# A three-layer transformer kernel on 8 cores: the attention openings in another order, low parts of weights on VectorE, and a QR tail that prepares the first layer

### Which function is being tuned?

```python
U, _ = qr(P)                          # P 288 x 64
R = expm(skew(silu(cond) @ W.T + b))  # 64 x 64 per batch
z = x @ U; x = x + (z @ R - z) @ U.T
for layer in (0, 1, 2):
    sh, sc, g, sh2, sc2, g2 = split(silu(cond) @ w_ada + b_ada, 6)
    h = ln(x) * (1 + sc) + sh
    q, k, v = h @ w_qkv + b_qkv
    if layer == 1: q, k = ln(q) * qn_g + qn_b, ln(k) * kn_g + kn_b
    x = x + g * (softmax(q @ k.T / sqrt(18)) @ v @ w_proj + b_proj)
    h = ln(x) * (1 + sc2) + sh2
    # layer 0: 4 experts, the best 2 of each token; layers 1 and 2: one MLP
    x = x + g2 * (gelu(h @ w1 + b1) @ w2 + b2)
```

### What does the change do?

- **QR step.** DVE's chain computes half = -0.5 lead + nrm/2, denom = max(lead, 0) + half, a masked column, signed and step, with constants in the instruction where a scalar was read from memory. It has one instruction more, and ACT one more square root (`half_nrm`).
- **Products of z.** Two of them are issued at a time, one in each half of PE's columns. So there are 6 steps of them instead of 12.
- **QR tail.** The fillers are gone. The eight last products are four pairs in eight PSUM banks, one of a pair in each half of the rows. DVE adds in that order and has the statistics of layer 0 among the adds; ACT makes the high weights of layer 0 and the deviations here. Class `Norm` holds these tensors.
- **Orders of the openings** in `Plan`, one for each layer. Layer 0: the projections of group 0 as q0, k0, q1, k1 (tiles), six values and two projections among the maxima, and the last two values behind them, where six values were in the opening (four among the maxima) and two in the main loop. Layer 1: one value ahead of the variance and one ahead of the spreads, four among the maxima. Layer 2: both first groups of projections, then five values, then the maxima with group 2 and one value.
- **Low parts of the weights** are all DVE's, and POOL keeps its memsets and the low parts of q and k. DVE makes the first piece and the bias rows ahead of the opening's tasks, and the second after the first xlow.
- **ACT** (layers 1 and 2) has the deviations after the first piece of high weights, and all three pieces ahead of the opening. In layer 0 it issues the copies of the first keys (three DMAs after each of the first four values), and SP only those of the queries.

```diff
+class Norm:
+    def __init__(self, nc, ctx, tag):
+        sb = lambda n, s, dt=F32: ctx.enter_context(nc.sbuf_tensor(tag + n, s, dt))
+        self.WH = sb("WH", [P, 2, NQKV], F32R)
...
+    def split(self, act, raw, i):
+        cols = PIECES[i]
+        act.activation(self.WH[:, :, cols], raw[:, 0:2, cols], ACT.Copy)
+        return act.activation(self.W8[:, cols], raw[:, 2, cols], ACT.Copy)
+    def deviation(self, act, eps, t):
+        return act.activation(self.std[:, t], self.mv[:, t, 1], ACT.Sqrt, bias=eps)
...
-        Z_AT = tuple(range(43, 55))
+        Z_AT = tuple(range(43, 49))
...
+                act.activation(half_nrm[:, s:s + 1], psG[0:RD, s % 2, 0:1], ACT.Sqrt, scale=0.25)
                 act.activation(nrm[:, s:s + 1], psG[0:RD, s % 2, 0:1], ACT.Sqrt).then_inc(n_ok, 1)
...
+            act.wait_ge(wqkv_in, 16)
+            for i in range(3):
+                norm0.split(act, room[:, 0:FT * NQKV].rearrange("p (f n) -> p f n", f=FT), i)
+            for c in range(CPB):
+                act.wait_ge(mv_ok, c + 1)
+                norm0.deviation(act, k["eps"][:, 0:1], slice(c * TPC, (c + 1) * TPC)).then_inc(std_ok, 1)
...
-            SELF = 5
+            SELF = 6
             for s in range(RD):
                 before, lead = s * SELF, psA[0:RD, 0:1]
                 dve.wait_ge(row_a, s + 1)
                 if s < LAST:
-                    dve.tensor_scalar(minus, lead, -1.0, None, ALU.mult).then_inc(dv, 1)
+                    dve.scalar_tensor_tensor(out=half, in0=lead, scalar=-0.5, in1=half_nrm[:, s:s + 1],
+                                             op0=ALU.mult, op1=ALU.add).then_inc(dv, 1)
+                    dve.scalar_tensor_tensor(out=masked, in0=lead, scalar=0.0, in1=A[:, s:s + 1],
+                                             op0=ALU.is_ge, op1=ALU.mult).then_inc(dv, 1)
+                    dve.wait_ge(dv, before + 1)
+                    dve.scalar_tensor_tensor(out=denom, in0=lead, scalar=0.0, in1=half, op0=ALU.max, op1=ALU.add).then_inc(dv, 1)
+                    dve.wait_ge(tn_ok, s + 1)
+                    dve.wait_ge(dv, before + 2)
+                    dve.scalar_tensor_tensor(out=signed, in0=masked, scalar=-2.0, in1=along[:, s:s + 1],
+                                             op0=ALU.mult, op1=ALU.add).then_inc(dv, 1)
                 dve.tensor_scalar(signs[:, s:s + 1], lead, 0.0, -2.0, ALU.is_ge, ALU.mult).then_inc(dv, 1)
                 if s == LAST:
                     break
-                dve.wait_ge(dv, before + 1)
-                dve.scalar_tensor_tensor(out=denom, in0=lead, scalar=minus, in1=nrm[:, s:s + 1], op0=ALU.max, op1=ALU.add).then_inc(dv, 1)
                 dve.wait_ge(dv, before + 3)
                 dve.reciprocal(inverse, denom).then_inc(dv, 1)
-                dve.wait_ge(tn_ok, s + 1)
-                dve.scalar_tensor_tensor(out=signed, in0=signs[:, s:s + 1], scalar=A[:, s:s + 1], in1=along[:, s:s + 1],
-                                         op0=ALU.mult, op1=ALU.add).then_inc(dv, 1)
-                dve.wait_ge(dv, before + 5)
-                dve.tensor_tensor(step, signed, inverse, ALU.mult).then_inc(xs, 1)
+                dve.wait_ge(dv, before + 6)
+                dve.scalar_tensor_tensor(out=step, in0=signed, scalar=0.5, in1=inverse, op0=ALU.mult, op1=ALU.mult).then_inc(xs, 1)
...
-            for t in range(TILES):
-                dve.wait_ge(tail_mm, 4 + t)
-                dve.tensor_tensor(x[:, t, :], x[:, t, :], last[t % 5][:, 0:C], ALU.add).then_inc(xo, 1)
+            for c in range(CPB):
+                for t in range(2):
+                    dve.wait_ge(tail_mm, 4 + 2 * c + t)
+                    for side in range(2):
+                        at, use = TPC * c + 2 * side + t, 2 * (2 * c + t) + side
+                        dve.tensor_tensor(x[:, at, :], x[:, at, :], last[use][:, 0:C], ALU.add).then_inc(xo, 1)
+                for at in range(TPC * c, TPC * (c + 1)):
+                    dve.wait_ge(xo, TPC * (c + 1))
+                    r = dve.bn_stats(norm0.stats[:, at, :], x[:, at, :])
+                r.then_inc(stat_ok, 1)
+                dve.wait_ge(stat_ok, c + 1)
+                for at in range(TPC * c, TPC * (c + 1)):
+                    r = dve.bn_aggr(norm0.mv[:, at, :], norm0.stats[:, at, :])
+                r.then_inc(mv_ok, 1)
...
-                    m = pe.matmul(psZ[0:RD, 0:ZW], Pn[:, a, :], xT[:, a, c * ZW:(c + 1) * ZW], start=(a == 0), stop=(a == 2))
+                    for side in range(2):
+                        at = (2 * c + side) * ZW
+                        m = pe.matmul(psZ[RD * side:RD * (side + 1), 0:ZW], Pn[:, a, :], xT[:, a, at:at + ZW], start=(a == 0), stop=(a == 2))
...
-            for t in range(TILES):
-                if t >= 5:
-                    pe.wait_ge(xo, t - 4)
-                pe.matmul(last[t % 5][:, 0:C], zT[:, t * P:(t + 1) * P], W2[:, :], start=True, stop=True).then_inc(tail_mm, 1)
+            for t in range(TILES // 2):
+                for side in range(2):
+                    rows_z = slice(RD * side, RD * (side + 1))
+                    m = pe.matmul(last[2 * t + side][:, 0:C], zT[rows_z, t * P:(t + 1) * P], W2[rows_z, :], start=True, stop=True)
+                m.then_inc(tail_mm, 1)
...
-        ahead = 6
+        ahead = 6 if norm else TPB
         if norm:
-            opening += [("bcen", 0, 0)] + p[0][:cut] + values[0:2] + p[0][cut:cut + 1] + values[2:3]
-            opening += p[0][cut + 1:cut + 2] + values[3:4] + p[0][cut + 2:]
-            opening += self.merge(self.maxima(0), p[1][:cut]) + values[4:ahead] + p[1][cut:cut + 2]
+            opening += [("bcen", 0, 0)] + p[0][0:cut:2] + p[0][1:cut:2] + values[0:1] + p[0][cut:cut + 2] + values[1:2] + p[0][cut + 2:]
+            opening += self.merge(self.maxima(0), self.merge(p[1][:cut], values[2:ahead])) + p[1][cut:cut + 2]
         elif self.few:
-            ahead = TPB
-            opening += p[0] + values[:4] + p[1] + values[4:] + self.merge(self.maxima(0), p[2] + p[3])
+            opening += p[0] + p[1] + values[:5] + self.merge(self.maxima(0), p[2] + values[5:6]) + values[6:] + p[3]
         else:
-            opening += p[0] + self.merge(self.maxima(0), values[:4]) + values[4:ahead]
+            opening += p[0][0::2] + p[0][1::2] + self.merge(self.maxima(0), values[:6] + p[1][:2]) + values[6:]
...
-                    at = start - 1 if i < 2 else start + 2 * (i - 2)
+                    if i < 2:
+                        continue
+                    at = start + 2 * (i - 2)
...
-                rows(0)
+                if prepared:
+                    stack_free(sp, 0)
+                    stack_queries(sp, 0)
+                else:
+                    rows(0)
...
-            low_weights(pool, w_lo, 0)
-            low_weights(pool, w_lo, 1, 3)
...
-            act.wait_ge(wqkv_in, 16 * (l + 1))
-            split_weights(0)
-            split_weights(1)
-            for c in range(CPB):
-                deviation(c)
-            act.wait_ge(small, SMALL)
+            if not prepared:
+                act.wait_ge(wqkv_in, 16 * (l + 1))
+                split_weights(0)
+                for c in range(CPB):
+                    deviation(c)
+                split_weights(1)
+                split_weights(2)
             for a, task in enumerate(plan.opening):
                 if a == CPB * (FT + 1):
-                    split_weights(2)
+                    act.wait_ge(small, SMALL)
                 part(task)
+                if prepared and task[0] == "v" and task[2] < 4:
+                    stack_free(act, 0)
+                    stack_keys(act, 0, (task[2],))
...
+                if not prepared:
+                    dve.wait_ge(std_ok, c + 1)
+                    dve.reciprocal(rstd[:, at], std[:, at]).then_inc(rstd_ok, 1)
+                    dve.wait_ge(rstd_ok, c + 1)
...
-            for c in range(CPB):
-                statistics(c)
-            dve.wait_ge(small, SMALL)
+            if not prepared:
+                for c in range(CPB):
+                    statistics(c)
             for c in range(CPB):
                 normalise(c)
+            low_weights(dve, w_lo, 0)
+            bias_rows()
             for a, task in enumerate(plan.opening):
                 if a == CPB * (FT + 1) + int(norm):
                     low_weights(dve, wv_lo, 2)
-                    bias_rows()
                 serve(task)
+                if task[0:3] == ("xlow", 0, 0):
+                    low_weights(dve, w_lo, 1, 3)
```

87 lines of the change are left out of this document (44 added, 43 removed).

### What did one profiled run look like?

How to read it: one execution, slowest core, us unless ns; L and a number is a source line. 1 busy time by engine, 2 the same in 40 slices (tenths; PEclk the granted TensorE clock), 3 DMA queues, 4 the chain that set the end, 5 groups by cost and what they waited for, 6 DMA issues and landing times. The chain is left out here.

```text
span 1419.1 us, 19963 instructions; the slowest of 8 cores (1408.6 to 1419.1 us)
## 1 busy us (share of the span) xinstructions
PE 1196.2 (84%) x7391; PEld 783.0 (55%) x7391; DVE 828.5 (58%) x1912; ACT 634.4 (45%) x945; POOL 257.4 (18%) x183
## 2 busy tenths in 40 slices
PE   5997789898896789798997779999999659878985
PEld 3454653444334679697997645444443348755445
DVE  6886857676843563737335564757577082463723
ACT  3332526565673233232333434656666524344562
POOL 1000500001002161406001211001010021067122
PEclk9999989999998687787898877989999879989797
DMA  7730010220203221200000020202020201012220
GB/s 175 169 102 1 16 48 24 58 52 8 56 1 109 97 75 71 88 1 0 1 0 2 0 58 7 54 2 53 8 52 9 86 31 68 1 29 61 57 98 9
DMA packets 20932, 65.26 MB, mean 46 GB/s; under 512 B 6952, under 2 KB 11032, under 8 KB 18916
## 3 DMA queue, kind: packets, MB, share of 16 engines
q1 hardware_dynamic: 18532, 60.45, 15.2%
q0 software_dynamic: 2304, 3.54, 1.1%
HBM read 42.55 MB, written 0.33 MB: 30 GB/s over the span
## 5 line engine op out<-in xcount | busy, mean ns | idle before, releaser
L1048 DVE TENSOR_REDUCE a_stats<-a_psM 128x1 f32<-128x512 f32 x520 | 330.4, 684 | 118.0 <-PE a_psM L1175 91.7
L913 ACT ACTIVATE a_shared<-a_psS 128x1024 f32<-128x1024 f32 (+1 forms) x320 | 284.9, 938 | 178.4 <-PE a_psS L1201 177.2
L1690 DVE TENSOR_TENSOR g_gl<-g_g,g_gh 128x512 fp32r<-128x512 f32 (+1 forms) x99 | 79.3, 803 | 200.2 <-ACT g_g L1658 196.3
L1175 PE MATMUL a_psM<-a_kh,a_qz 64*128 64x512 f32 x469 | 171.6, 489 | 15.4 <-DVE a_stats L1048 4.1
L1215 PE MATMUL a_psO<-a_shared,a_v 128*32 128x512 f32 (+1 forms) x1280 | 166.5, 594 | 0.8 <-ACT a_shared L913 0.7
L1201 PE MATMUL a_psS<-a_qr,a_kr 55*128 55x512 f32 (+1 forms) x640 | 152.9, 431 | 8.9 <-DMA a_qr<-a_mh 3.7
L1175 PEld LDWEIGHTS a_psM<-a_kh,a_qz 64*128 64x128 f32 x469 | 71.3, 195 | 153.3 <-DVE a_stats L1048 119.9
L1201 PEld LDWEIGHTS a_psS<-a_qr,a_kr 55*128 55x128 f32 x640 | 84.2, 201 | 43.0 <-ACT a_shared L913 24.4
L1657 ACT ACTIVATE g_gh<-g_psU,f_b1e 128x512 fp32r<-128x512 f32 (+1 forms) x63 | 41.5, 659 | 129.8 <-PE g_psU L1719 129.6
L1734 PE MATMUL g_psA<-f_W2H,g_gh 128*128 128x288 f32 x234 | 73.8, 315 | 14.3 <-DVE g_gl L1690 7.4
L1734 PE MATMUL g_psA<-f_W2L,g_gh 128*128 128x288 f32 x234 | 72.9, 312 | 0.0
(11 more groups left out here) (316 smaller groups left out, 2380.2 us busy)
## 6 DMA issues: line engine op xcount, KB each, us to landing
r_wc<-in_w_cond SPq DMA_DIRECT2D x6, 1741.5 KB
f_raw<-in_w SPq DMA_DIRECT2D x5, 1728.0 KB, 9.7
f_raw<-in_w SPq DMA_DIRECT2D x6, 1296.0 KB, 12.0
room<-in_wqkv SPq DMA_DIRECT2D x3, 2304.0 KB, 10.4
a_qr<-a_qh SPq DMA_DIRECT2D x64, 72.0 KB
a_kr<-a_kh SPq DMA_DIRECT2D x64, 72.0 KB
a_qz<-a_qh SPq DMA_DIRECT2D x64, 36.0 KB
a_qr<-a_ql SPq DMA_DIRECT2D x32, 72.0 KB
```

What stands on the lines that cost most here:

```text
L913: act.activation(probs[kt % 2][:, 2 * pr:2 * pr + 2, :], psS[:, 2 * pr:2 * pr + 2, 0:QW], ACT.Exp, scale=SCALE).then_inc(ex, 1)
L1048: r = dve.tensor_reduce(mx[:, h * TPW + t, c:c + 1], ps, AX, ALU.max)
L1175: r = pe.matmul(ps, qz[n % 2][rows, h % 2, t * P:(t + 1) * P], kh[unit % 2][rows, keys], start=True, stop=True)
L1690: dve.tensor_tensor(gl[:, g % GS, :], g32[:, g % GS, :], gh[:, g % GS, :].bitcast(F32), ALU.subtract).then_inc(glow, 1)
```

### How long did it take before?

| | |
|---|---|
| median of 3 runs | 1429.52 us |
| the runs | 1414.14, 1430.98, 1429.52 us |
| profiled execution, its own time | 1420.84 us |
| its span on the slowest core (core 3) | 1419.1 us |
| spans of the 8 cores | 1408.6 to 1419.1 us |
| granted clocks of the 8 cores | 0.884 to 0.900 |
| PE busy | 1196.2 us, 84% |
| DVE busy | 828.5 us, 58% |
| ACT busy | 634.4 us, 45% |
| POOL busy | 257.4 us, 18% |
| rotate | 0 to 141.1 us |
| attention of layer 0: start, first scores | 141.1, 207.05 us |
| attention of layer 1: start, first scores | 774.7, 864.91 us |
| attention of layer 2: start, first scores | 1239.8, 1311.48 us |

### What did the forecast say?

PE was taken to bound the attention loops, a DVE-PE-ACT chain the QR loop, DVE the openings' maxima. Terms of 7, 13, 14 and 11 us sum to 45; from two starting points, the middle is 1380 us, range 1356 to 1404.

### Faster or slower?

Run time went down by 2.6%.

| | before | changed |
|---|---|---|
| median of 4 runs each | 1422.98 us | 1383.45 us |
| lowest, highest | 1414.14, 1430.98 | 1378.21, 1431.03 |
| profiled execution, its own time | 1420.84 | 1387.52 |
| its cores' spans | 1408.6 to 1419.1 | 1361.9 to 1385.8 |

The ratio is 0.9742, with a 95% interval of 0.9702 to 0.9781: 37 us of the 1423, between 31 and 42. The highest run has one die at a lower clock than the other; the ratio leaves it out, and without it the median is 1379.4 us. The forecast was 1380 us, 1356 to 1404, and 45 us less.

A forecast was written before the change was run, and what follows sets the result against it.

The forecast's parts named there:

- All four terms: QR loop -7 us, opening of layer 0 -13, of layer 1 -14, of layer 2 -11; sum 45 us.
- two starting points 9 us apart: Subtracting the sum from the profiled 1420.8 us gave 1375.8, from the three-run median 1429.5 gave 1384.5; the middle was taken.
- QR loop: 63 QR steps: shorter DVE chain saves 5.5 us, four steps without z products 2 us; -7 us, bounds 0 to -11.
- Start to first projection: Each layer's attention start: first projection earlier by 5.0, about 4 and 3.1 us, with POOL's low parts of weights gone.
- The maxima as a stretch of PE: Merged maxima in layers 0 and 1: PE work of 24.6 and 23.4 us; in layer 0 PE becomes the bound.
- The sign that I had named: Merged stretches: PE busy over nine tenths, granted clock at least 0.95.
- Behind the turn in layer 0: Layer 0, end of maxima to first scores: two values at 2.24 us and six maxima, 6.4 us; -9.3 us.
- The low-clock rival: Values and maxima in merged stretches run at PE's low clock, swallowing the gain: 1427 to 1436 us; chance 0.06.
- Layer 1's opening: Layer 1, attention start to first scores: computed -16 us, taken as -14, bounds -7 to -17; maxima's stretch +2.
- Layer 2: Layer 2's opening: both projection groups first, scores at 1297.8 instead of 1311.48; computed -13.7 us, taken as -11, bounds -6 to -15.
- Half the gain: Openings and QR: memsets block long, QR chain does not shorten, DVE stays the bound; 22 us gained, about 1402; chance 0.15.
- More than I took: Openings leave PE at full clock and the loops behind run above their 0.89: about 1365 us; chance 0.07.

The follow-up runs named there:

- the sixth value alone: Changed kernel with six values instead of five ahead of layer 2's maxima, only group 2's projections among them; layer 2's first projection to first scores 52.0 us, 2.4 longer.
- closing both at once: Changed kernel with a value ahead of the turn in every layer, late bias rows in layer 2, six values ahead of its maxima: 1376.8 us, ratio to before 0.9686.

### Why the forecast came out near, and which steps missed

All four terms missed on the same side, but none by a half: the single steps added up to 52 us, I took 45, and the ratio gives 37. The 7 us that I cut off came from no row but from guesses about the low clock and POOL. That the time itself came within 4 us has a share of luck in it: 1380 was the middle between two starting points 9 us apart.

- **QR loop (-7, measured -4.8).** The step that failed is the size of the chain's saving: 0.13 us a step over 42 steps, so 5.5 us. By the starts of the A updates on core 3 the first 32 steps took 54.5 us instead of 57.1 and the last nine 14.4 instead of 15.3, which is 0.08 to 0.09 a step, and the steps 33 to 44, beside the exponential, gained 0.1 us in all. The chain was to fall to 0.76 and fell to 0.83, and the mean period of the A updates to 1.77 instead of 1.70. I had counted three links that read a scalar from memory, and there were two, the denominator (0.21 to 0.15) and the signed column (0.19 to 0.15): the third, at 29.13 above, took 0.15 before as well. The run with the chain of before gives 3.1 us for it. The products of z were the other term, 2 us for four steps: on PE two at a time took 1.12 us and one 1.11, as expected (the first row is from before, the second from the changed kernel), and a step with them 2.10 against 2.09, but only three steps fell, to 1.62 (with the chain of before 1.70), and gave 1.2 us. The first update comes 0.4 us later than before, the tail is 0.4 us shorter than before.

```profile
98.82 1.11 PE L490 MATMUL r_psZ<-r_xT,r_Pn 96*64 96x256 f32 x2
```

```profile
98.71 1.12 PE L540 MATMUL r_psZ<-r_xT,r_Pn 96*64 96x256 f32 x4
```

- **Start to first projection (-5.0, -4, -3.1, measured -3.8, -3.7, -2.1).** Its working on DVE held in layer 0: normalising ended 7.4 us after the start against 7.5, and the first projection stood at 14.3 against 14.1. What was wrong there was the row that I took for before: on core 3 the first projection was 19.2 us after the start, in the mean of the cores 18.0. The same holds for the turn to the scores in layer 0: 15.6 us on core 3, 13.3 in the mean. Those two account for 3.5 us of the layer's shortfall. Layer 2's missing 1.0 us isn't explained by it (18.1 on core 3 against 18.2) and stays open.
- **The maxima as a stretch of PE (24.6 and 23.4 us, measured 23.9 and 26.3).** Right in layer 0, at a clock of 1.00. In layer 1 the clock among the maxima was 0.83 to 0.90. The sign that I had named, at least 0.95 in the merged stretches, came on all cores in layer 0, on none in layer 1 and on five in layer 2.
- **Behind the turn in layer 0 (-9.3, measured -5.5).** The failed step: "two values at 2.24". On core 3 the second took 4 us, at the low clock, behind the 2.16 us of waiting for the turn. Where the clock stayed full, on core 1, the stretch took 5.8 us against the 6.4 of the forecast; the mean was 7.8. With a value ahead of the turn it took 4.7 us on every core. The low-clock rival had the right mechanism and, in this layer, the wrong place: not within the merged stretch, but behind it. The loop behind, of which two values were taken (-4.5), gave 2.6.
- **Layer 1's opening (-14, measured -11.7).** Each step held, but for the +2 that was +5.8. The 3.3 us of its loop are not counted, for the reason given above.
- **Layer 2 (-11, measured -7.8 with its loop).** The failed step is the order. The 5.9 us that were gained behind the first projection came with the rest of the change, as they are there with the old order too, and the new order gained 0. I counted PE's idle time ahead of the values as saved. It was, but the first projections then ran at the low clock after 3.9 us of waiting (1216 to 1224, 1.19 us a pair instead of 0.70; 3.3 to 3.9 us and a clock of 0.50 to 0.65 on the eight cores), 1.9 us of new idle time stood ahead of the maxima on core 3 and on three others, and the work behind the turn took 11.6 us instead of 10.6 on five cores and 13.1 to 16.2 on the three where the clock fell:

```profile
1216.02 0.79 PE L1159 MATMUL a_psS<-a_XH,n_WH 128*128 128x256 f32 x2 [3.90 <-DVE a_X L1080]
...
1218.81 1.19 PE L1159 MATMUL a_psM<-a_XH,n_WH 128*128 128x512 f32 x2 [0.93 <-DVE n_W L853]
...
1242.09 1.19 PE L1222 MATMUL a_psS<-a_kr,a_qr 54*128 54x512 f32 x3 [1.90 <-issue]
```

- **The rivals.** Half the gain: its point on DVE's load has a grain (the late bias rows gained nothing in layers 0 and 1, since DVE is the chain), but the memsets did not cost more than taken, and PE was the fuller engine among the maxima of layer 0. More than I took: not seen. Its 0.89 was read off a window that holds the experts as well: layer 0's loop ends at 440 us, not at 620, and up to there PE is busy for 209.5 of 233 us at 0.98. In the mean of the cores the loops of layers 0 and 1 ran at 0.96 and 0.91 before and at 0.95 and 0.92 after.
- **Not run alone:** the statistics in the tail, and ACT's high weights ahead of the opening. In layer 0 the first projection is 1.1 us earlier than before even with the low parts on POOL again; which of the two, or else, brings that is not shown.
- The Trainium skill (TensorE: Matmul & The Clock Gate, section "HAM oscillation — how this bites in real kernels") says that a PE that idles between bursts of work swings between clock levels. The trace agrees in the main: 2.98 to 3.06 us of idle time at the turn of layer 2 were followed by 0.63 to 0.68 on all eight cores, and 0.4 us at the turn of layer 0 by 1.00 on all eight. In between it is no fixed price: the 2.0 to 2.2 us in the changed kernel were followed by anything from 0.51 to 1.00, on core 3 by 0.58 in layer 0 and by 1.00 in layer 2. In layer 1, whose clock is low among the maxima already, it was 0.62 to 0.90 behind the turn even with the wait cut to 0.76 us. The cure was to leave PE one value of work for the wait.

### What carries over to other kernels?

Where PE must wait for the last of a chain of reductions, put independent matmul work between the last product and the dependent one: the wait costs its own length and, on most cores here, the low clock of what comes behind it. Before counting on a new order, add up the work and the idle time between two fixed points: an order that closes one gap and opens another gains nothing (layer 2: 0 us, and the sixth value alone cost 2.4), and closing both at once gained 5.1 us there. Take the landmarks of before from all cores, not from the slowest one, as a single core's clock drops count as gains that the change doesn't bring.

### What did the runs show of the hardware?

- An instruction of DVE on one column took 0.15 us with its scalar in the instruction, and 0.19 or 0.21 when it read it from memory. The two such links in each of the 63 dependent steps, with one instruction more, were worth 3.1 us.
- Two matmuls with a result of 64 rows by 256 columns, one in each half of the columns of the array, took no longer than one: 1.12 against 1.11 us for both of their passes.
- A normalise of DVE over 288 columns (0.41 us alone) that met a memset or a subtraction of POOL ended 0.16 to 0.18 us after POOL's instruction: it cost 0.4, 0.5 and 1.3 us beside memsets and 1.8 beside a subtraction. One over 96 columns cost nothing.
- A wait of PE of 2.2 us ahead of a dependent matmul was followed by the low clock on seven cores of eight, one of 3.0 us on all eight, and one of 0.4 us on none, in the stretches named above.
- SP's DMA issues follow each other every 0.74 us when it issues alone, and take 0.70 each. While ACT issues too, as in the changed kernel from 164 to 178 us, SP's take 0.7 to 1.5 and ACT's 0.7 to 1.4 each: 25 issues in 13.8 us, 0.55 each, so two queues together are faster than one, but not twice as fast.
